# Transposing phase 1's normalized tokens by DMA instead of on TensorE, with the routing's weight loads moved behind it

## The edit

Phase 1's transposes leave TensorE, and its copies leave VectorE; SyncE issues them as DMA transposes ahead of the load of phase 2's x. Phase 1's statistics, reciprocal deviation and normalizing come one chunk sooner. GpSimd waits for the landing of these transposes before it issues `slot_init`, the routing's weights and the biases. The slot mean's product moves from group 6 to group 9 of phase 1, and the hidden bias from chunk 10 to chunk 11. `turns(p)` counts the landings of a buffer anew, since phase 1 now takes part.

```diff
--- before.py
+++ after.py
@@ -43,7 +43,7 @@
 
 
 ROUTE = [max(12 + 6 * p, 8 * (p - 2) + 2) for p in range(NPH)]
-NORM = {1: (3, 5, 6), 2: (9, 11, 12)}
+NORM = {1: (2, 4, 5), 2: (9, 11, 12)}
 NORM.update((q, (6 * q - 1, 6 * q + 2, 6 * q + 3)) for q in range(3, 11))
 NORM.update((q, (8 * q - 22, 8 * q - 18, 8 * q - 17)) for q in range(11, NPH))
 NORM[3], NORM[12] = (14, 18, 20), (74, 78, 80)
@@ -85,7 +85,7 @@
 
 def turns(p):
 
-    return 64 * ((p - 2) // 3 + 1)
+    return 64 * len(range(p if p < 4 else (p - 1) % 3 + 1, p + 1, 3))
 
 
 def w_bank(g):
@@ -117,6 +117,7 @@
     load_x(0)
     sy.wait_ge(sem["ld_wp1"], 16)
     load_x(1)
+    transpose_xn(1)
     load_x(2)
     sy.dma_start(out=t.bias_s, in_=t.i_sel).then_inc(sem["ld_rows"], 16)
     sy.dma_start(out=t.s0_h[0:64, :], in_=t.i_slot[:, 0:512]).then_inc(sem["ld_rows"], 16)
@@ -180,6 +181,7 @@
         gp.dma_start(out=t.wp[:, j], in_=t.i_wp_pk[:, j * 3072:(j + 1) * 3072]).then_inc(
             sem[f"ld_wp{j}"], 16)
     gp.wait_ge(sem["ld_wp6"], 16)
+    gp.wait_ge(sem["ld_xf1"], turns(1))
     gp.dma_start(out=t.s0_bf[0:64, :], in_=t.i_slot[:, 0:512]).then_inc(sem["ld_s0"], 16)
     gp.dma_start(out=t.s0_bf[64:128, :], in_=t.i_slot[:, 512:1024]).then_inc(sem["ld_s0"], 16)
     gp.dma_start(out=t.cw[:, 0], in_=t.i_w1s_pk.rearrange("p (k f) -> p k f", k=ND)).then_inc(
@@ -253,14 +255,14 @@
     W, X, S = t.bank[0:4], t.bank[5:8], t.bank[4]
     Xb = [x.bitcast(BF16) for x in X]
 
-    def xn_transposes(p, i):
-
-        if 4 * p + i >= 2:
-            pe.wait_ge(sem["ve_xnf"], 4 * p + i - 1)
-        pe.wait_ge(sem["se_ln"], 4 * p + i + 1)
+    def xn_transposes(i):
+
+        if i >= 2:
+            pe.wait_ge(sem["ve_xnf"], i - 1)
+        pe.wait_ge(sem["se_ln"], i + 1)
         for k in range(ND):
             mm = pe.transpose(Xb[i % 2][:, k * 128:(k + 1) * 128],
-                              t.xn_tm[:, p, i, k * 128:(k + 1) * 128], t.ident)
+                              t.xn_tm[:, 0, i, k * 128:(k + 1) * 128], t.ident)
         mm.then_inc(sem["pe_xT"], 1)
 
     def slot_init_T():
@@ -301,8 +303,8 @@
         mm.then_inc(sem["pe_aT"], 1)
 
     def xn_landed(p):
-        if p < 2:
-            pe.wait_ge(sem["ve_xnf"], 4 * p + 4)
+        if p == 0:
+            pe.wait_ge(sem["ve_xnf"], 4)
         else:
             pe.wait_ge(sem[f"ld_xf{p % 3}"], turns(p))
 
@@ -492,18 +494,15 @@
 
     pe.wait_ge(sem["ld_const"], 16)
     for i in range(TPT):
-        xn_transposes(0, i)
+        xn_transposes(i)
     for ph in range(NPH):
         for j in range(ND):
             for c in range(3):
                 g, J = 3 * j + c, ph * ND + j
                 gate_group(ph, j, c)
-                if ph == 0 and g in (21, 22):
-                    xn_transposes(1, 2 * (g - 21))
-                    xn_transposes(1, 2 * (g - 21) + 1)
                 if ph == 1 and g == 0:
                     slot_init_T()
-                if ph == 1 and g == 6:
+                if ph == 1 and g == 9:
                     slot_mean()
                 if c == 2 and J - 6 in ROUTE:
                     slots(ROUTE.index(J - 6))
@@ -652,9 +651,9 @@
         ve.tensor_scalar(t.vv[:, i0:i1], t.mv[:, i0:i1, 1], EPS, None, ALU.add).then_inc(
             sem["ve_mom"], 1)
 
-    def xn_feature(p, i):
-        ve.wait_ge(sem["pe_xT"], 4 * p + i + 1)
-        ve.tensor_copy(t.xn_f[:, p, :, i * 128:(i + 1) * 128],
+    def xn_feature(i):
+        ve.wait_ge(sem["pe_xT"], i + 1)
+        ve.tensor_copy(t.xn_f[:, 0, :, i * 128:(i + 1) * 128],
                        Xb[i % 2].rearrange("p (k n) -> p k n", k=ND)).then_inc(sem["ve_xnf"], 1)
 
     def constants():
@@ -839,20 +838,14 @@
         if h == 0:
             constants()
     for i in range(TPT):
-        xn_feature(0, i)
+        xn_feature(i)
     for ph in range(NPH):
         for j in range(ND):
             J = ph * ND + j
-            if J == 7:
-                xn_feature(1, 2)
-                xn_feature(1, 3)
             recurrence(ph, j)
             if J == 8:
                 slot_mean()
-            if J == 6:
-                xn_feature(1, 0)
-                xn_feature(1, 1)
-            if J == 10:
+            if J == 11:
                 hidden_bias()
             if J - 2 in ROUTE:
                 top8(ROUTE.index(J - 2))
```

## The computation

```python
xn = layernorm(x)
# gated recurrence over the tokens, one state per feature
w, k = split(xn @ Wp + bp); u = xn @ Wu + bu       # three T x 1024 projections
gate = sigmoid(w)
s[t] = gate*(s[t-1]*tanh(k) + u) + (1-gate)*s[t-1]
attn = s @ Wo + bo
# routing to 64 slots
h = gelu([xn, mean(slot_init)] @ w1 + b1)
alpha = softmax_over_top8((h @ w2 + b2) / (|tau| + 0.1))
S_in = normalized(alpha.T @ xn)                      # 64 x 1024
S = ... GRU cell, self attention, layernorm, wvp     # on 64 slots, small
ffn = (alpha @ S) @ wo + bo
out = x + attn + ffn
```

## Baseline

| | before |
|---|---|
| time, median of 3 runs | 1098.89 us (1098.66 to 1099.58) |
| profiled execution: its own time / span of its slowest core | 1097.89 us / 1096.3 us |
| TensorE matmuls busy | 1065.2 us (97%) |
| VectorE busy | 641.8 us (59%) |
| ScalarE busy | 458.4 us (42%) |
| chain that ended last, by engine | PE 82%, SyncE's queue 7%, DMA 6% |
| PE waits, 0 to 100 us | 17.2 us for the normalizing (14.9 us of it once, before phase 0), 0.9 us for VectorE's copies, 0.9 us for `wp` |

### Its profile

The page is one execution under the profiler, slowest core; times in us unless marked ns, Lnnn a source line. Parts: engine busy times, 40 slices in busy tenths (PEclk is TensorE's granted clock), DMA queues, the critical chain, the costliest instruction groups (busy, mean ns, idle before and its releaser), DMA issues.

```text
span 1096.3 us, 15600 instructions; the slowest of 8 cores (1093.7 to 1096.3 us)
## 1 busy us (share of the span) xinstructions
PE 1065.2 (97%) x5401; PEld 484.9 (44%) x5509; DVE 641.8 (59%) x1123; ACT 458.4 (42%) x693; POOL 21.3 (2%) x41
## 2 busy tenths in 40 slices
PE   3999999999999999999999999999999999999998
PEld 1444444444444444444444444444444444444443
DVE  3676756767666766765757676647567333333323
ACT  4256474674684584555475563634244000000000
POOL 0010000000000000000000000010000000000000
PEclk9999999999999999999999999999999999999999
DMA  8992318413528437528050508186794899999998
GB/s 164 200 220 57 115 38 193 117 58 96 155 39 192 116 77 155 154 35 197 1 126 28 154 1 192 25 147 109 117 171 127 286 336 326 316 335 324 326 326 301
DMA packets 98567, 176.79 MB, mean 161 GB/s; under 512 B 62359, under 2 KB 66875, under 8 KB 92731
## 3 DMA queue, kind: packets, MB, share of 16 engines
q1 hardware_dynamic: 80907, 111.61, 36.2%
q0 software_dynamic: 8224, 30.63, 17.8%
q10 hardware_dynamic: 9360, 33.56, 7.5%
HBM read 143.49 MB, written 48.23 MB: 175 GB/s over the span
## 4 chain that ended last, share of the span: by engine, by line
PE 82%; SPq 7%; DMA 6%; DVE 1%; issue 1%; DVEq 1%; ACT 1%; ACTq 0%
PE ps L352 58%; PE ps L329 10%; PE ps L577 9%; DMA sb_ys<-ys_out 4%; SPq L140 4%; SPq L146 3%; PE ps L290 1%; DMA out<-sb_xo 1%; PE ps L339 1%; DMA sb_x_sl<-x 1%; DVEq L643 1%; PE ps L595 1%; PE ps L371 1%; PE ps L405 1%; DVE sb_cols L642 0%
## 5 line engine op out<-in xcount | busy, mean ns | idle before, releaser
L352 PE MATMUL ps<-sb_xn_f,sb_wp 128*128 128x512 bf16 x2995 | 675.8, 380 | 6.0 <-DVE sb_xn_f L657 0.9
L352 PEld LDWEIGHTS ps<-sb_xn_f,sb_wp 128*128 128x128 bf16 x3072 | 298.4, 98 | 359.5 <-issue 8.6
L716 DVE SCALAR_TENSOR_TENSOR sb_a_sb<-sb_g_sb,sb_s_sb 128x512 f32<-128x512 f32 x128 | 88.6, 693 | 177.9 <-ACT sb_s_sb L985 172.5
L912 DVE TENSOR_TENSOR sb_xo<-ps,sb_xo 128x1024 f32<-128x1024 f32 x63 | 75.3, 1222 | 161.9 <-PE ps L595 94.7
L982 ACT ACTIVATE sb_g_sb<-ps,sb_cols 128x512 f32<-128x512 f32 x128 | 87.6, 685 | 188.0 <-PE ps L352 184.4
L726 DVE TENSOR_TENSOR_SCAN sb_ys<-sb_a_sb,sb_ys,sb_b_sb 128x512 bf16<-128x512 f32 x120 | 154.1, 1284 | 9.0
L985 ACT ACTIVATE sb_s_sb<-ps,sb_cols 128x512 f32<-128x512 f32 x128 | 87.5, 683 | 106.4 <-PE ps L352 103.6
L577 PE MATMUL ps<-sb_Wo,sb_yo 128*128 128x512 bf16 x564 | 125.1, 379 | 0.7 <-issue 0.2
L19 ACT ACT_TABLE_LOAD x95 | 121.9, 1283 | 2.7 <-PEq L1105 1.1
L329 PE MATMUL ps<-sb_xn_f,sb_w1t 128*128 128x512 bf16 x505 | 120.1, 379 | 0.4
L642 DVE BATCH_NORM_STATS2 sb_cols<-sb_x_sl 128x6 f32<-128x512 f32 x128 | 81.1, 675 | 49.8 <-DMA sb_x_sl<-x 49.8
(11 more groups left out here) (151 smaller groups left out, 285.5 us busy)
## 6 DMA issues: line engine op xcount, KB each, us to landing
sb_x_sl<-x SPq DMA_DIRECT2D x32, 1024.0 KB, 9.5
sb_xo<-x SPq DMA_DIRECT2D x32, 1024.0 KB, 36.9
out<-sb_xo ACTq DMA_DIRECT2D x63, 512.0 KB, 12.6
ys_out<-sb_ys SPq DMA_DIRECT2D x14, 1024.0 KB, 11.9
sb_yo<-ys_out SPq DMA_DIRECT2D x9, 1024.0 KB, 41.0
sb_wp<-wp_pk POOLq DMA_DIRECT2D x8, 768.0 KB, 11.6
sb_cw<-Whh_pk POOLq DMA_DIRECT2D x6, 1024.0 KB, 17.1
sb_ys<-ys_out SPq DMA_DIRECT2D x5, 1024.0 KB, 42.7
```

The lines of the kernel that those rows point to most:

```text
L352: mm = pe.matmul(W[w_bank(g)], t.wp[:, j].rearrange("p (c k m) -> p c k m", c=3, k=ND)[:, c, k], t.xn_f[:, ph % 3, k, :], start=(k == 0), ...
L716: ve.scalar_tensor_tensor(t.a_sb, t.g_sb[:, j % 2, :], -2.0, t.s2_sb[:, j % 2, :], ALU.mult, ALU.mult)
L912: ve.tensor_add(t.xo[n % NXB][:, i, :], t.pair[i], t.xo[n % NXB][:, i, :]).then_inc(sem["ve_add"], 1)
```

## Timing with the edit

Slower: a run takes 1.1% more time than it did.

| | before | after |
|---|---|---|
| time, median | 1098.83 us (1098.66 to 1099.58) | 1110.76 us (1109.35 to 1111.39) |
| profiled execution: span of its slowest core | 1096.3 us | 1109.8 us |
| TensorE matmuls busy | 1065.2 us (97%) | 1066.6 us (96%) |
| VectorE / ScalarE busy | 641.8 / 458.4 us | 639.0 / 458.5 us |

The ratio is 1.0108, with a 95% interval of 1.0096 to 1.0119: slower by 1.1%, outside the predicted range. Executions in which some of the cores show a lower granted clock than the others are left out of every time and ratio; in the last experiment that is every execution, so that only its undisturbed cores are read.

The account below looks back on a forecast made before the run. TensorE, busy 97%, was taken as the bound: 2.2 us saved, some 1.7 us waiting for transposes, phase 1 only 0.4 us sooner, then slot transposes 2.6 us later through slot_init; 1101.6 us, range 1098.6 to 1104.5.

Parts of the forecast that it names:

- the seam of phases 0 and 1: Where phase 0 passes to phase 1: a microsecond won or lost there should reach the end in full.
- the larger cost: Behind phase 1's first group: slot_init, issued after the transposes land, makes the slot transposes run 2.6 us later.
- slot_init's landing time: At the seam: 6.5 us before, behind another load; put at 4 to 6 us alone, beside phase 2's x load.
- the load beside it: At the seam: the load of x for phase 2, beside which slot_init was put at 4 to 6 us.
- the normalizing, one chunk sooner: On phase 1's tokens, before the transposes: one chunk (5.2 us) sooner, ending at about 61.3 instead of 66.50.
- as read from phase 2: Phase 2's four DMA transposes took 7.4 us from first issue to last landing; phase 1's tokens therefore land at about 68.7.
- 1.7 forecast: Before phase 1: TensorE stands still some 1.7 us until phase 1's transposed tokens land.
- 66.98 forecast: End of phase 0: without transposes between them, TensorE's last three gate groups, starting at 61.79, end at 66.98.
- The routing's weights: Behind the seam: they shift by about 12 us but are first needed after 88, so no wait is expected.
- TensorE's transposes, 2.2 us by the forecast: Between phase 0's last three gate groups: removing phase 1's transposes saves 2.2 us of TensorE time.
- 0.4 sooner was forecast: Start of phase 1: after the wait for the transposes, it comes only 0.4 us sooner than before.

Follow-up runs that it names:

- the last experiment: Changed kernel with slot_init issued early and phase 1's statistics and normalizing at old chunks (3, 5, 6); time not compared, undisturbed dies' median spans 1103.0 to 1105.0 us.

## Afterwards

### Why the prediction was wrong

The forecast was slower by 2.8 us; it became slower by 11.9. The direction was right, and so was the place of the loss, the seam of phases 0 and 1. Two terms of the sum were much too small, and one was left out.

- **Main cause.** The change makes GpSimd issue slot_init only when phase 1's transposes have landed, and TensorE needs it one group later, for the slot transposes. On the slowest core TensorE stood still for it for 7.45 us. With the late fetch put by itself into the kernel before, that kernel became 8.8 us slower (ratio 1.0080). With slot_init issued early again in the changed kernel, 4.7 us of loss were left (ratio 1.0043, against 1.0108 and, on another chip, 1.0089 for the whole change). The prediction named this as the larger cost but gave it 2.6 us.
- **The failing step: slot_init's landing time.** The prediction took 6.5 us to landing from the kernel before, put it at 4 to 6 in the new place, and so had the slot transposes 2.6 us later. On the slowest core slot_init took 8.1 to 8.9 us to land. The load of x for phase 2 is issued at 71.24, just ahead of it. With that load held back until slot_init had landed, slot_init took 2.3 to 4.1 us on the eight cores. The prediction named the load beside it and still sized the term as though it were small. The Trainium skill, "DMA: Bandwidth & Descriptors", section "Queues, rings and completion order", says that a DMA engine takes turns between the queues that have work for it, a packet at a time; by that, a small load on one queue shares the engines with a large one on another. These runs agree, with 8.5 us beside x and 3.3 us without it (medians on the slowest core of each).
- **The second failing step: the normalizing, one chunk sooner, "ends at about 61.3".** That took for granted that x was there. In the kernel before, x's second half had landed at 51.5 us on core 6 and was first read at 54.37, so that 2.9 us could be won and not 5.2. In the changed kernel this core is the slowest: x landed at 53.0, VectorE stood 4.19 us for it with its recurrence behind, TensorE waited 1.86 us for that recurrence, and the normalizing began at 60.97 instead of 61.86, only 0.9 us sooner. From its end to phase 1 the way grew from 2.7 us (69.17 - 66.50) to 7.6 (73.17 - 65.61); that is 4.9 us more, less the 0.9, and so phase 1 came 4.0 us later. Between the cores the first transpose was issued from 60.5 to 65.7.
- **What the sum left out: the clock.** On the slowest core the granted clock fell from 1.00 to 0.50, the 1.2 GHz level, between 74 and 75 us. That is in the first group behind the 3.24 us wait for the transposes (2.35 us instead of 1.89), before the wait for slot_init began. On five of the eight cores that group still ran at full clock, and the clock fell in the wait for slot_init. On the slowest core it stayed low through that wait and for some 5 us of work behind it: 13 matmuls took 5.12 us, against 8 in 1.73 at full clock. That is 5.12 - 13 x 0.216 = 2.3 us lost in these matmuls; behind the slot transposes 1.4 us of loss are left at the end, and where the rest came back was not followed. The Trainium skill, "TensorE: Matmul & The Clock Gate", section "Part 1: The HAM clock gate", gives the same two levels, 1.2 GHz after idle time and 2.4 GHz after sustained work; the trace agrees, with 0.50 in the idle stretch and 0.97 to 1.00 from 88 us on.
- **What was right.** The transposes took 69.8 + 3.3 - 65.7 = 7.4 us from first issue to last landing, as read from phase 2. TensorE waited 3.2 us for them (1.7 forecast), though it came only at 69.9 us (66.98 forecast). The routing's weights were issued 18 us later than before, and TensorE waited for them on no core. And TensorE's transposes, 2.2 us by the forecast, did leave the seam; what they took is inside a wait now.

In sum for the slowest core: phase 1 started 4.0 us later (0.4 sooner was forecast), the slot transposes came another 8.1 us later, and 1.4 us were lost behind them, together 13.5 us of span.

### What to carry to other kernels

When a load is moved behind another transfer, look for its earliest reader, and split off the small piece that is needed at once. With the 2 MB of routing weights and the 128 KB of slot_init both behind the transposes the kernel lost 0.9 to 1.1%, with neither 1.1%, and with the weights alone behind them 0.4%. Take a load's landing time from a stretch with the same traffic beside it. Before work is moved ahead, work out when its data land (issue plus landing time), on every core: the gap from there to the first read is all that can be won, here 2.9 us and not a chunk of 5.2. Add the clock: where a wait lets it fall, the matmuls behind the wait run slow, here 13 of them by 2.3 us in all.

### What was not expected of the hardware

DMA transposes suffered much more from weight loads in flight than I had put down: with the routing's weights crossing them, 13.6 us instead of 7.5 passed from the first issue to TensorE's first matmul on the new tokens on the slowest core. One issue was held for 7.1 us, and TensorE's wait grew from 3.2 to 9.3 us.

Equal loads landed several microseconds apart on different cores. In the changed kernel phase 1's x was issued at 21.4 us on the fastest core and at 24.1 us on the slowest. Its second half was read from 48.0 us on without a wait on the fastest, and only at 53.1 us after a wait on the slowest. In the kernel before the issues were as far apart (21.5 to 24.4 us) and VectorE waited on no core for this x; the earlier normalizing carried the spread to the end.
